# A decoder block on one core: the discarded squares of the FFN go to the room of q2, by halves

## The chip, the cores and the metric

The kernel runs on one core of a Trainium2 chip. The metric is device time in microseconds (us) for one execution of the whole program; the kernel before took 1054.63 us, the median of three runs (1053.6 to 1056.89). PE is the matmul engine, ACT the scalar engine, DVE the vector engine, POOL GpSimd, SP the engine that issues the DMAs.

## The reference

One decoder block on x of 8 batches x 256 tokens x 512: a state-space mixer (projections, a causal convolution, chunks of 64, gating, output projection), causal attention of 16 heads against a context of the same shape, and a feed-forward part (FFN), each behind a layer norm and added to the residual. The change is in the FFN, with two quantised linear layers:

```python
def simple_rms_norm(x, dim):
    rms = jnp.sqrt(jnp.mean(x * x, axis=-1, keepdims=True) + EPS_RMS)
    return x / rms * dim ** (-0.5)
def activation_quant(x):
    scale = 127.0 / jnp.clip(jnp.max(jnp.abs(x), axis=-1, keepdims=True), EPS_Q)
    return jnp.clip(jnp.round(x * scale), -128, 127) / scale
def bit_linear(x, w, b, dim_in):
    x_q = activation_quant(simple_rms_norm(x, dim_in))
    return jnp.einsum('bsd,od->bso', x_q, weight_quant(w)) + b
h = jax.nn.gelu(bit_linear(x, w1, b1, DIM), approximate=False)   # 512 -> 2048
return bit_linear(h, w2, b2, INNER)                               # 2048 -> 512
```

So each token's 2048 values behind the GELU need the sum of their squares and the maximum of their magnitudes before they can be requantised to whole numbers.

## The kernel before

**Batches and passes.** The program is unrolled over passes i = -1 to 9. In a pass each engine works through a list of steps written out by hand, in a fixed order. A step has a half: "M" is the mixer of batch i, "E" the early part of batch i + 1, "R" the rest (attention and FFN) of batch i - 1, "L" the last store of batch i - 2, "V" and "W" preparations of the weights. There are three lists per engine: the head for i below 1, the body for i = 1 to 7 (it runs the FFN of batches 0 to 6), and the tail for i = 8 and 9 (the FFN of batch 7, with no mixer beside it; called the drain below). Between engines everything is ordered by semaphores.

**The FFN of one tile.** A batch has two tiles of 128 tokens, t = 0 and 1. In order:
- DVE `quant_a`, `quant_b` (the centred row goes to `xc`, a tile of 128 x 512 f32, and its maximum and scale are found), ACT `quant` (scales `xc` in place), DVE `quant_c` (whole numbers to `qb`, bf16).
- PE `turn_q` transposes `qb`, ACT `turn_q` copies it out to `q1T`. PE `ffn_in` multiplies with w1 into four banks (line 965), DVE `ffn_in` moves these to `hb`, 128 x 2048 f32 (line 1236), ACT `gelu` works on four pieces of 512 (line 1438).
- ACT `gelu_sq` squares the four pieces and sums them by the accumulator output (line 1447). The squares themselves are never read: they all go to `xc`, and each square waits until the one before has written it. The sums go to `parts`.
- DVE `requant_a` takes the maxima of the four pieces (line 1242) and then, once all four squares are done (`g_sq`), adds up their sums (line 1246). POOL takes a root, DVE `requant_b` makes the scale (line 1184), ACT `requant` scales `hb` in two halves (line 1454), DVE `requant_c` writes whole numbers to `q2`, 128 x 2048 bf16, in two halves (line 1260).
- PE `ffn_out` transposes q2 in two halves of eight (line 973), ACT `ffn_out` copies each half to `q2T` (line 1459), PE multiplies with w2 (line 980), DVE adds the residual and stores (line 1268), SP writes to memory.

**Orders around the change.** ACT's body has, of these steps and their neighbours: `gelu 0`, a mixer square, `gelu_sq 0`, a mixer exponential, `requant 0`, `ffn_out 0`, ..., `gelu 1`, a mixer square, `gelu_sq 1`, `requant 1`, ..., `ffn_out 1`. ACT's tail has `gelu 0`, `gelu_sq 0`, `quant 1`, `turn_q 1`, `requant 0`, `gelu 1`, `gelu_sq 1`, `ffn_out 0`, `requant 1`, `ffn_out 1`. DVE's body has `requant_a 0`, a mixer step, `requant_b 0`, the mixer's `combine 2`, `requant_c 0`, `quant_b 1`, and later `requant_a 1`, the mixer's `sum`, `requant_b 1`, `requant_c 1`. DVE's tail has `quant_a 1`, `requant_a 0`, `quant_b 1`, `quant_c 1`, `requant_b 0`, `requant_c 0`, `ffn_in 1`, `requant_a 1`. PE's tail ends with `turn_q 1`, `ffn_in 1`, `ffn_out 0`, `ffn_out 1`.

**PE's zero matmuls.** Before PE fills a bank of psum it runs a number of matmuls of zeros into it (line 421), and only then waits for its data. The table FILL gives the number per step for batch 0, for batches 1 to 6 and for batch 7:

```python
('q2', 0, 0): (9, 16, 28),
('q2', 0, 1): (10, 5, 0),
('o', 0): (4, 9, 13),
```

**Room.** `xc` and `q2` are separate. `q2` holds 2048 bf16 values per partition, as many bytes as 1024 f32 values, twice what `xc` holds. Between PE's transposes of q2 for one tile and DVE's `requant_c` of the next nobody uses it.

Of the kernel before, what the change touches and what calls it, by code (L numbers as in the profile page):

```python
# [17 lines left out]
F32 = mybir.dt.float32  # L18
BF16 = mybir.dt.bfloat16
ACT = mybir.ActivationFunctionType  # L20
# [292 lines left out]
def wait(eng, signal, b, k=None):  # L313

    v = signal.value(b, k)
    if isinstance(v, int) and v <= 0:
        return
    eng.wait_ge(signal.sem, v)
# [119 lines left out]
def decoder_block(nc, x, ctx, ctxT, vectors, win_in, wout_in, w1_in, b1, w2_in, b2, out):  # L438
    B, T, H = x.shape
    NT = T // P  # L440
# [16 lines left out]
    with es:  # L457
        def sb(name, shape, dt=F32):
            return es.enter_context(nc.sbuf_tensor(name, shape, dt))

        def sig(name, per, unit=1):
            return Signal(es, nc, name, per, unit)
# [64 lines left out]
        hb = sb("hb", [P, INNER])  # L527
# [7 lines left out]
        prob = sb("prob", [P, 2, 3 * P])  # L535
        xc = sb("xc", [P, H])
        q2 = sb("q2", [P, INNER], BF16)
        qb = sb("qb", [P, H], BF16)
        q1T = sb("q1T", [P, KH, P], BF16)
        q2T = sb("q2T", [P, KI, P], BF16)  # L540
# [7 lines left out]
        parts = sb("parts", [P, NT, 2, 4])  # L548
# [17 lines left out]
        def uses(takes, halves):  # L566

            return lambda i: [(AHEAD[half], u) for half, step, n in phase(PE_ORDER, i) if half in halves
                              for u in takes.get(step, lambda n: [])(n)]

        M = Ring(es, nc, "psM", 3, uses(m_takes, "EM"), B, STEADY)
        R = Ring(es, nc, "psR", 4, uses(r_takes, "RL"), B, STEADY, [("S", 2 * p) for p in range(AH // 2)])
# [54 lines left out]
        g_sq, g_sum, g_var = sig("g_sq", 4 * NT), sig("g_sum", NT), sig("g_var", NT)  # L627
        qb_ready = sig("qb_ready", NT)
# [358 lines left out]
        def _(dve):  # L987
# [191 lines left out]
            def scale_of(b, t, amax, r, weight, ready, chain):  # L1179

                col = lambda n: pt[:, n, t:t + 1]
                chain.link(v.tensor_scalar(col(r + 2), amax, col(r), 1e-5, ALU.mult, ALU.max))
                chain.link(v.reciprocal(col(r + 4), col(r + 2)))
                v.tensor_scalar(col(r + 1), col(r), col(r + 4), 127.0, ALU.mult, ALU.mult).then_inc(ready.sem, 1)
                chain.link(v.tensor_scalar(col(r + 3), col(r + 2), wmean[:, weight:weight + 1], None, ALU.mult))

            def rest(step, n, b, chain):
                t = n
# [21 lines left out]
                                    ALU.add).then_inc(f_var.sem, 1)  # L1210
                if step == "quant_b":
                    if t:
                        wait(dve, g_sq, b, 4 * t)
                    else:
                        wait(dve, g_sq, b - 1)
                    v.tensor_scalar(xc[:, :], x2[:, t, :], mvp[:, t, 0:1], None, ALU.subtract).then_inc(xc_ready.sem, 1)
                    wait(dve, xc_ready, b, t + 1)
                    chain.link(v.tensor_reduce(pt[:, 4, t:t + 1], xc[:, :], AX.X, ALU.max, apply_absolute_value=True))
                    wait(dve, f_rstd, b, t + 1)
                    scale_of(b, t, pt[:, 4, t:t + 1], 8, 0, f_scale, chain)  # L1220
# [7 lines left out]
                if step == "ffn_in":  # L1228
# [4 lines left out]
                    for n in range(4):  # L1233
                        ps = R.wait_filled(dve, b, ("h1", t, n))
                        c = slice(512 * n, 512 * n + 512)
# [18 lines left out]
                if step == "requant_c":  # L1254
                    for n in range(2):
                        c = slice(1024 * n, 1024 * n + 1024)
# [24 lines left out]
            def half_out(b, n, chain):  # L1281
# [13 lines left out]
                v.tensor_tensor(x3, x3, x1[:, :, 256 * n:256 * n + 256], ALU.add).then_inc(x2_ready.sem, 1)  # L1295

            pipeline(dve, DVE_ORDER, mixer, rest, late, E=dve_e, M=dve_m, R=dve_r, L=dve_l)


        @block.scalar  # L1300
        def _(act):
            a_ = nc.scalar
# [100 lines left out]
            def rest(step, n, b, chain):  # L1403
                t = n
                if step == "turn_in":
                    for name, dst in (("qT", qT),):
                        for t in range(NT):
                            ps = R.wait_filled(act, b, (name, t))
                            i = a_.copy(dst[:, :, P * t:P * t + P], ps[:, :].rearrange("p (k n) -> p k n", k=KH))
                            R.drain(i, b, (name, t))  # L1410
                if step == "aexp":
                    R.wait_filled(act, b if n else b - 1, *(("PT", h % AH) for h in (2 * n - 2, 2 * n - 1)))
                    wait(act, max_ready, b, n + 1)
                    for h in (2 * n, 2 * n + 1):
                        ps = R.tile(b, ("S", h))
                        for t in range(NT):
                            i = a_.activation(prob[:, h % 2, P * t:P * t + P * (t + 1)], ps[:, P * t:P * t + P * (t + 1)],  # L1417
                                              ACT.Exp, bias=nb[:, h, t:t + 1], scale=1.0, accum_out=rs[:, h, t:t + 1])
                        R.drain(i, b, ("S", h))
                if step == "evac_p":  # L1420
                    for h in (2 * n, 2 * n + 1):
                        evac_probT(b, h)
                if step == "evac_o":
                    ps = O.wait_filled(act, b, ("OT", n))
                    if n >= 2:
                        O.wait_drained(act, b, ("T", n // 2 - 1))
                    O.drain(a_.copy(oT[n % 2], ps[:, 0:T]), b, ("OT", n))
                if step == "quant":
                    wait(act, f_scale, b, t + 1)
                    a_.activation(xc[:, :], xc[:, :], ACT.Identity, bias=magic_col[:, 0:1], scale=pt[:, 9, t:t + 1]).then_inc(f_magic.sem, 1)  # L1430
                if step == "turn_q":
                    ps = R.wait_filled(act, b, ("qb", t))
                    i = a_.copy(q1T[:, :, :].rearrange("p k n -> p (k n)"), ps[:, :].bitcast(BF16)[:, 0:H])  # L1433
                    R.drain(i, b, ("qb", t))
                if step == "gelu":
                    for n in range(4):
                        R.wait_drained(act, b, ("h1", t, n))
                        a_.activation(hb[:, 512 * n:512 * n + 512], hb[:, 512 * n:512 * n + 512],
                                      ACT.Gelu).then_inc(gelu_ready.sem, 1)
                if step == "gelu_sq":  # L1440
                    wait(act, qb_ready, b, t + 1)
                    for n in range(4):
                        c = slice(512 * n, 512 * n + 512)
                        wait(act, gelu_ready, b, 4 * t + n + 1)
                        if n:
                            wait(act, g_sq, b, 4 * t + n)
                        a_.activation(xc[:, :], hb[:, c], ACT.Square, accum_out=parts[:, t, 0, n:n + 1]  # L1447
                                      ).then_inc(g_sq.sem, 1)
                if step == "requant":
                    wait(act, g_sq, b, 4 * t + 4)  # L1450
                    wait(act, g_scale, b, t + 1)
                    for n in range(2):
                        c = slice(1024 * n, 1024 * n + 1024)
                        a_.activation(hb[:, c], hb[:, c], ACT.Identity, bias=magic_col[:, 0:1],
                                      scale=pt[:, 17, t:t + 1]).then_inc(g_magic.sem, 1)
                if step == "ffn_out":
                    for n in range(2):
                        ps = R.wait_filled(act, b, ("q2", t, n))
                        i = a_.copy(q2T[:, 8 * n:8 * n + 8, :].rearrange("p k n -> p (k n)"), ps[:, :].bitcast(BF16)[:, :])  # L1459
                        R.drain(i, b, ("q2", t, n))  # L1460

            def evac_probT(b, h):
                ps = R.wait_filled(act, b, ("PT", h))
                if h >= 4:
                    O.wait_filled(act, b, ("OT", h // 4 - 1))
                i = a_.copy(probT[h % 4], ps[:, 0:3 * P])  # L1466
                R.drain(i, b, ("PT", h))

            pipeline(act, ACT_ORDER, mixer, rest, late, E=act_e, M=act_m)


# [154 lines left out]
```

## Time and profile before

| | us |
|---|---|
| median of three runs | 1054.63 |
| lowest, highest | 1053.6, 1056.89 |
| the profiled execution, by its own time | 1058.66 |
| its span, first to last instruction | 1056.7 |
| PE, DVE, ACT busy | 981.4, 736.8, 718.7 |

The profile is of one execution. Times in it are microseconds from the first instruction. A row of the timeline is one instruction, or several alike merged (x16): its start, its duration, engine, line of the kernel, operation, output <- input, and in brackets the idle time of the engine just before it with the instruction that released it. Durations of neighbours can overlap. The granted clock of PE (PEclk) is a share of full speed, 2.4 GHz; 0.50 is 1.2 GHz. Over the span it was 0.989. Some matmul records are missing (x15 where the code has 16).

### The profile page before, as it was taken

The page shows a single profiled execution, that of the slowest core. Times are in us where ns is not written, and L with a number is a line of the kernel's source. Part 1 is how long each engine was busy: PE and PEld are TensorE (multiplying, and loading weights), DVE is VectorE, ACT ScalarE, POOL GpSimd, SP SyncE. Part 2 cuts the span into 40 slices and gives each one's busy share as a digit, 9 for nine tenths or more (in the row PEclk, how much of TensorE's full clock was granted, in tenths as well). Part 3 has the DMA queues.
Part 4 walks back from the last instruction along what each step waited for, and adds up shares of the span by engine and source line. Part 5 has one row for each costly group of instructions (what it writes and reads, how often), then busy time and mean ns, then how long its engine had stood idle before and what let it go on. Part 6 is the DMA issues. An engine that isn't in the chain of part 4 may idle for free. (4 is left out here: it accounts for less than half of the span.)

```text
span 1056.7 us, 20997 instructions
## 1 busy us (share of the span) xinstructions
PE 981.4 (93%) x7967; PEld 705.6 (67%) x7997; DVE 736.8 (70%) x1539; ACT 718.7 (68%) x1505; POOL 377.7 (36%) x306
## 2 busy tenths in 40 slices
PE   6997899999998999999998999999998999899857
PEld 4876487756775577666875577665876577675534
DVE  6777386876778676885868677785878666784354
ACT  2575287865888478873888468874878558874645
POOL 9265203740336303650237203660136303561010
PEclk9999999999999999999999999999999999999988
DMA  9447131120321022220313103320313002311000
GB/s 295 141 142 250 40 83 41 41 71 1 92 69 53 31 53 57 65 71 1 93 42 81 31 21 74 81 71 1 93 41 78 34 3 71 81 46 34 2 1 21
DMA packets 30820, 68.62 MB, mean 65 GB/s; under 512 B 5888, under 2 KB 10496, under 8 KB 30592
## 3 DMA queue, kind: packets, MB, share of 16 engines
q1 hardware_dynamic: 30720, 67.29, 22.8%
q8 instruction: 63, 1.03, 0.4%
q14 instruction: 37, 0.30, 0.1%
HBM read 62.56 MB, written 4.72 MB: 64 GB/s over the span
## 5 line engine op out<-in xcount | busy, mean ns | idle before, releaser
L769 PE MATMUL psM<-xT,winT 128*128 128x256 f32 (+1 forms) x1152 | 262.1, 381 | 4.4 <-ACT xT L1320 4.4
L1519 POOL TENSOR_TENSOR lring<-lring,tokc 128x1024 f32<-128x1024 f32 x64 | 126.5, 1976 | 371.7 <-ACT tokc L1367 231.4
L769 PEld LDWEIGHTS psM<-xT,winT 128*128 128x128 f32 (+1 forms) x1152 | 210.3, 187 | 43.6 <-issue 8.7
L1417 ACT ACTIVATE prob<-psR,nb 128x128 f32<-128x128 f32 (+1 forms) x256 | 104.3, 425 | 24.4 <-DVE nb L1278 18.3
L884 PE MATMUL psM<-woutT,gs 128*128 128x512 f32 x256 | 114.9, 602 | 1.0 <-POOL gs L1545 1.0
L421 PE MATMUL psM<-zero 128*128 128x256 bf16 x734 | 95.3, 279 | 9.8 <-POOL minus_half L1500 6.9
L1034 DVE TENSOR_TENSOR lring<-lring,gramd 128x1024 f32<-128x1024 f32 x64 | 83.7, 1320 | 14.4 <-ACT lring L1401 14.1
L421 PEld LDWEIGHTS psM<-zero 128*128 128x128 bf16 x734 | 70.5, 100 | 25.6 <-POOL minus_half L1500 6.8
L1023 DVE SCALAR_TENSOR_TENSOR xs<-psM,vec,xs 128x255 f32<-128x255 f32 (+2 forms) x192 | 82.2, 475 | 6.9 <-ACT xs L1337 4.4
L884 PEld LDWEIGHTS psM<-woutT,gs 128*128 128x128 f32 x256 | 48.5, 192 | 56.7 <-issue 54.7
L1508 POOL TENSOR_TENSOR pt<-pt,minus_half 128x1 f32<-128x1 f32 (+1 forms) x40 | 24.3, 609 | 169.6 <-DVE pt L1193 72.7
L1401 ACT ACTIVATE lring<-lring 128x1024 f32<-128x1024 f32 x64 | 67.7, 1062 | 25.2 <-DVE lring L1136 24.7
L1136 DVE TENSOR_SCALAR lring<-lring 128x1024 f32<-128x1024 f32 x64 | 45.5, 712 | 47.2 <-POOL lring L1519 46.9
L1277 DVE TENSOR_REDUCE nb<-psR 128x2 f32<-128x256 f32 x64 | 26.9, 421 | 72.3 <-PE psR L902 71.5
L807 PE MATMUL psM<-xbd,lring 128*64 128x32 f32 x2048 | 70.0, 224 | 5.8 <-DVE lring L1034 5.8
L807 PEld LDWEIGHTS psM<-xbd,lring 128*64 128x64 f32 x2048 | 66.6, 139 | 11.9 <-issue 10.0
L965 PE MATMUL psR<-w1T,q1T 128*128 128x512 bf16 x241 | 60.2, 403 | 8.6 <-ACT q1T L1433 8.2
L421 PE MATMUL psR<-zero 128*128 128x256 bf16 x462 | 65.2, 275 | 3.0 <-ACT prob L1417 2.9
L1466 ACT COPY att<-psR 128x384 f32<-128x384 f32 x128 | 54.5, 492 | 14.9 <-PE psR L910 13.9
L1337 ACT ACTIVATE xs<-psM,vec 128x256 f32<-128x256 f32 x64 | 32.6, 560 | 44.2 <-PE psM L769 44.0
L1545 POOL TENSOR_TENSOR gs<-xs,gs 128x512 f32<-128x512 f32 x32 | 42.0, 1313 | 50.4 <-issue 28.5
L902 PE MATMUL psR<-kq 32*128 32x128 f32 (+1 forms) x512 | 59.1, 348 | 0.0
(185 smaller groups left out, 1980.5 us busy)
## 6 DMA issues: line engine op xcount, KB each, us to landing
lring<-cum_rows SPq DMA_DIRECT2D x128, 256.0 KB, 4.7
x_in<-in_x_dram SPq DMA_DIRECT2D x8, 512.0 KB, 7.3
winT<-in_winT_dram SPq DMA_DIRECT2D x8, 512.0 KB, 8.4
kq<-in_ctxT_dram SPq DMA_DIRECT2D x8, 512.0 KB, 4.8
cx<-in_ctx_dram SPq DMA_DIRECT2D x8, 512.0 KB, 3.9
out_dram<-ot SPq DMA_DIRECT2D x16, 256.0 KB, 2.3
hb<-in_w1T_dram SPq DMA_DIRECT2D x8, 256.0 KB, 6.8
att<-in_w1T_dram SPq DMA_DIRECT2D x8, 256.0 KB, 5.8
```

The costliest lines, as they stand in the source:

```text
L421: pe.matmul(bank[:, 0:256], self.zeros[:, 0:P], self.zeros[:, :], start=True, stop=True, skip_group_check=True)
L769: ins = pe.matmul(ps[0:n, T * j:T * j + T], winT[:, k, c0:c0 + n], xT[:, k, :], start=(k == 0), stop=(k == KH - 1))
L807: ins = pe.matmul(ps[64 * a:64 * a + 64, :].rearrange("p (c n) -> p c n", c=2)[:, :, HP * h:HP * h + HP], lring[:, (NT * g + a) % NR, CH * ...
L884: ins = pe.matmul(ps[:, :], gs[:, k, P * n:P * n + P], woutT[:, k, :], start=(k == 0), stop=(k == CT - 1))
L902: ins = pe.matmul(R.tile(b, ("S", h))[:, o:o + P * (t + 1)], qT[r:r + AD, k, P * t:P * t + P], kT[r:r + AD, k, 0:P * (t + 1)], start=False ...
L965: ins = pe.matmul(ps[:, :], q1T[:, k, :], w1T[:, k, 512 * n:512 * n + 512], start=(k == 0), stop=(k == KH - 1))
L1023: last = v.scalar_tensor_tensor(out=acc[:, j, d:T], in0=ps[:, T * j:T * j + T - d], scalar=cw[:, kt, TAPS - 1 - d:TAPS - d], in1=acc[:, j, ...
L1034: v.tensor_tensor(t, t, gramd[:, a, :].unsqueeze(1).to_broadcast([P, HG, CH]), ALU.mult).then_inc(lm_ready.sem, 1)
L1401: a_.activation(t, t, ACT.Exp).then_inc(exp_ready.sem, 1)
L1417: i = a_.activation(prob[:, h % 2, P * t:P * t + P * (t + 1)], ps[:, P * t:P * t + P * (t + 1)], ACT.Exp, bias=nb[:, h, t:t + 1], scale=1. ...
L1466: i = a_.copy(probT[h % 4], ps[:, 0:3 * P])
L1519: g_.tensor_tensor(t, t, tokc[:, a, HG * g:HG * g + HG].unsqueeze(2).to_broadcast([P, HG, CH]), ALU.subtract).then_inc(diff_ready.sem, 1)
```

## The change

`gelu_sq` writes its unused squares to `q2` instead of `xc`: `q2` is seen as 1024 f32 values, and the pieces alternate between its two halves. A square therefore waits for the one two before it (n = 2 and 3), no longer for the one before it. Before the first of them ACT waits until PE has transposed the second half of the previous tile's q2 (`("q2", t - 1, 1)`, or that of the batch before), where it waited for `qb_ready`. `quant_b`, which writes `xc`, waits for the whole numbers of the tile before (`qb_ready`), no longer for its squares. No order of steps and no FILL count is altered.

```diff
--- before.py
+++ after.py
@@ -535,6 +535,7 @@
         prob = sb("prob", [P, 2, 3 * P])
         xc = sb("xc", [P, H])
         q2 = sb("q2", [P, INNER], BF16)
+        squares = q2[:, :].bitcast(F32)
         qb = sb("qb", [P, H], BF16)
         q1T = sb("q1T", [P, KH, P], BF16)
         q2T = sb("q2T", [P, KI, P], BF16)
@@ -1210,9 +1211,9 @@
                                     ALU.add).then_inc(f_var.sem, 1)
                 if step == "quant_b":
                     if t:
-                        wait(dve, g_sq, b, 4 * t)
+                        wait(dve, qb_ready, b, t)
                     else:
-                        wait(dve, g_sq, b - 1)
+                        wait(dve, qb_ready, b - 1)
                     v.tensor_scalar(xc[:, :], x2[:, t, :], mvp[:, t, 0:1], None, ALU.subtract).then_inc(xc_ready.sem, 1)
                     wait(dve, xc_ready, b, t + 1)
                     chain.link(v.tensor_reduce(pt[:, 4, t:t + 1], xc[:, :], AX.X, ALU.max, apply_absolute_value=True))
@@ -1438,13 +1439,13 @@
                         a_.activation(hb[:, 512 * n:512 * n + 512], hb[:, 512 * n:512 * n + 512],
                                       ACT.Gelu).then_inc(gelu_ready.sem, 1)
                 if step == "gelu_sq":
-                    wait(act, qb_ready, b, t + 1)
+                    R.wait_filled(act, b if t else b - 1, ("q2", t - 1 if t else NT - 1, 1))
                     for n in range(4):
                         c = slice(512 * n, 512 * n + 512)
                         wait(act, gelu_ready, b, 4 * t + n + 1)
-                        if n:
-                            wait(act, g_sq, b, 4 * t + n)
-                        a_.activation(xc[:, :], hb[:, c], ACT.Square, accum_out=parts[:, t, 0, n:n + 1]
+                        if n >= 2:
+                            wait(act, g_sq, b, 4 * t + n - 1)
+                        a_.activation(squares[:, 512 * (n % 2):512 * (n % 2) + 512], hb[:, c], ACT.Square, accum_out=parts[:, t, 0, n:n + 1]
                                       ).then_inc(g_sq.sem, 1)
                 if step == "requant":
                     wait(act, g_sq, b, 4 * t + 4)
```

## Rows read from the trace of the kernel before

**Rows 1.** The page's part 1: busy us (share of the span) and instructions.

```profile
PE 981.4 (93%) x7967; PEld 705.6 (67%) x7997; DVE 736.8 (70%) x1539; ACT 718.7 (68%) x1505; POOL 377.7 (36%) x306
```

**Rows 2.** Timeline of ACT, batch 3 tile 0: start, us, engine, line, op, idle.

```profile
568.93 0.61 ACT L1447 ACTIVATE xc<-hb 128x512 f32<-128x512 f32 x1
569.45 0.19 ACT L1447 ACTIVATION_READ_ACCUMULATOR xc<-hb 128x1 f32 x1
...
571.36 0.63 ACT L1447 ACTIVATE xc<-hb 128x512 f32<-128x512 f32 x1
...
574.36 2.36 ACT L1454 ACTIVATE hb<-hb,magic_col,pt 128x1024 f32<-128x1024 f32 x2
```

**Rows 3.** Timeline of ACT, the exponentials of the attention, batch 4.

```profile
629.51 0.19 ACT L1417 ACTIVATION_READ_ACCUMULATOR prob<-psR,nb 128x1 f32 x1
629.60 0.47 ACT L1417 ACTIVATE prob<-psR,nb 128x256 f32<-128x256 f32 x1
```

**Rows 4.** Timeline of DVE, batch 3 tile 0.

```profile
569.80 2.46 DVE L1242 TENSOR_REDUCE parts<-hb 128x1 f32<-128x512 f32 x4
...
572.29 0.16 DVE L1246 TENSOR_REDUCE pt<-parts 128x1 f32<-128x4 f32 x1
...
573.90 0.21 DVE L1184 TENSOR_SCALAR pt<-pt 128x1 f32<-128x1 f32 x1
...
575.62 0.69 DVE L1260 TENSOR_SCALAR q<-hb 128x1024 bf16<-128x1024 f32 x1
...
576.75 0.69 DVE L1260 TENSOR_SCALAR q<-hb 128x1024 bf16<-128x1024 f32 x1 [0.44 <-ACT hb L1454]
```

**Rows 5.** Timeline of PE, batch 3 tile 0.

```profile
576.37 0.62 PE L973 MATMUL psR<-ident,q 128*128 128x128 bf16 x8 [1.22 <-DVE q L1260]
576.82 0.71 PE L421 MATMUL psR<-zero 128*128 128x256 bf16 x5
577.50 0.62 PE L973 MATMUL psR<-ident,q 128*128 128x128 bf16 x8
```

**Rows 6.** Timeline of ACT, batch 3 tile 1, the requantisation.

```profile
600.61 2.37 ACT L1454 ACTIVATE hb<-hb,magic_col,pt 128x1024 f32<-128x1024 f32 x2 [3.93 <-DVE pt L1184]
```

**Rows 7.** Timeline of DVE, batch 0 tile 0.

```profile
209.19 0.16 DVE L1246 TENSOR_REDUCE pt<-parts 128x1 f32<-128x4 f32 x1 [0.17 <-ACT xc L1447]
```

**Rows 8.** Timeline of ACT, the drain (batch 7, both tiles).

```profile
1025.30 0.61 ACT L1447 ACTIVATE xc<-hb 128x512 f32<-128x512 f32 x1
...
1028.00 0.63 ACT L1447 ACTIVATE xc<-hb 128x512 f32<-128x512 f32 x1
...
1040.38 0.61 ACT L1447 ACTIVATE xc<-hb 128x512 f32<-128x512 f32 x1
...
1043.44 1.90 ACT L1459 COPY q2T<-psR 128x1024 bf16<-128x1024 bf16 x2
```

**Rows 9.** Timeline of DVE, the drain, tile 0.

```profile
1025.65 2.45 DVE L1242 TENSOR_REDUCE parts<-hb 128x1 f32<-128x512 f32 x4
...
1028.83 0.16 DVE L1246 TENSOR_REDUCE pt<-parts 128x1 f32<-128x4 f32 x1 [0.72 <-ACT xc L1447]
```

**Rows 10.** Timeline of PE, the drain, tile 1.

```profile
1041.92 1.06 PE L973 MATMUL psR<-ident,q 128*128 128x128 bf16 x16
1042.81 1.58 PE L421 MATMUL psR<-zero 128*128 128x256 bf16 x13
1044.71 3.40 PE L980 MATMUL psR<-w2T,q2T 128*128 128x512 bf16 x15 [0.32 <-ACT q2T L1459]
```

**Rows 11.** Windows: stretch, its us, busy us (instructions) per engine, PEclk, DMA share, GB/s.

```profile
920.70:924.00 3.30, 2.40 (x6) 1.02 (x8) 2.43 (x4) 3.20 (x4) 3.07 (x2) 0.50 0.29 66
```

**Rows 12.** Timeline of PE, the two slow first FFN matmul groups.

```profile
920.06 0.40 PE L957 MATMUL psR<-ident,qb 128*128 128x128 bf16 x4 [1.83 <-DVE qb L1227]
921.60 4.61 PE L965 MATMUL psR<-w1T,q1T 128*128 128x512 bf16 x15 [1.15 <-ACT q1T L1433]
...
1018.10 5.83 PE L965 MATMUL psR<-w1T,q1T 128*128 128x512 bf16 x15 [1.15 <-ACT q1T L1433]
```

## What the change should do to the time, step by step

> **What bounds the kernel now.** I read first the shares of the page: PE is busy 93% of the span, ACT 68%, DVE 70% [rows 1]. So time taken off ACT shows in the end only where PE, or the DVE work that PE waits for, is waiting for ACT at that moment. PE's share also holds matmuls on zeros (line 421), whose counts are written out by hand. They run ahead of the real wait, so an earlier release is worth at most the idle time left behind them.
>
> Then the timeline of ACT, because the change is four instructions of ACT per tile (128 tokens; 8 x 2 = 16 tiles). The squares start 0.81 us apart on average, (571.36 - 568.93) / 3, though each holds the engine 0.61 to 0.63 us and its accumulator read 0.19 us more, overlapping [rows 2]: each waits until the one before has written the shared `xc`. Then, beside it, DVE and PE for tile 0 of a middle batch [rows 4, 5]; these rows stand nearly alike in batches 1 to 5. Then what ACT waits for in tile 1 [rows 6], batch 0 [rows 7], and the drain, in which only the FFN of batch 7 is left and no mixer work covers anything [rows 8 to 10].
>
> **The change, part by part.**
> *Pitch of the squares.* An accumulating activation with no such wait behind it lets its successor start 0.09 us after its read starts (629.51 to 629.60) [rows 3]. A square's read starts 0.52 us in (568.93 to 569.45) [rows 2], so the pitch without a wait is 0.61 to 0.62 us; I take 0.62. The wait that stays looks back two squares, and at 0.62 us each that one has been over for some 0.4 us. Three distances go from 2.43 us to 1.86: 0.57 us a tile, 9.1 us of ACT over 16 tiles. Bounds: 0 (the accumulator orders them anyway) and 3 x (0.81 - 0.52) = 0.87 us (reads free). The Trainium skill (ScalarE: Activation LUTs, "What ACT_TABLE_LOAD costs") lets back-to-back ACTIVATEs overlap by about 93 ns; by that alone, with reads that cost nothing, the pitch is 0.52 us and the sum below would be 0.3 us lower. The rows with a read in between decide for 0.62.
>
> *Body, tile 0, batches 1 to 5.* Behind the squares ACT does an exponential and then the requantisation (574.36) [rows 2] without idle time. Shifted 0.57 us it would start at 573.79, but its scale is made by DVE until 573.90 + 0.21 = 574.11, and DVE isn't held by ACT: it reads the sums at 572.29, straight behind its own four reductions (569.80 + 2.46 = 572.26), with no idle time [rows 4]. So requantisation starts at about 574.15, 0.21 us earlier. The first half of q2 gains nothing: DVE comes to it at 575.62 out of `combine`, without idle time [rows 4], and PE's 1.22 us of idle time ahead of its transposes stays [rows 5]. The second half did wait 0.44 us for ACT (576.75) and comes 0.21 us earlier [rows 4]. PE transposes it at 577.50; its five zero matmuls from 576.82 on (256 columns at 2.4 GHz, 0.107 us each) end at 577.36, so PE gains 0.14 us [rows 5]. From there PE runs without idle time, and the DVE and POOL work that feeds it hangs on the same second half, so the 0.14 us stays. Five batches: 0.70 us. Batch 0: DVE waits 0.17 us for the squares [rows 7], and that reaches PE's first transposes: 0.17 us. Batch 6, whose steps lie at other distances: 0, at most 0.14. Sum of the body: -0.87 us.
>
> *Body, tile 1.* ACT's requantisation waits 3.93 us for its scale [rows 6], whose DVE instruction stands in DVE's order behind the mixer's `sum`, which waits for PE. 0.57 us less of squares is more idle time there: 0.
>
> *The waits that change.* `quant_b` on DVE no longer waits for the squares but for DVE's own earlier `qb`. In all passes that run the FFN `requant_a`, which waits for the same squares, stands before it on DVE: 0. `gelu_sq` now waits for PE's transposes of the previous tile's q2. In the body ACT's own `ffn_out` of that tile, which waits for just these, comes earlier in ACT's order: 0 in those 14 tiles and in tile 0 of the drain. In tile 1 of the drain it does not: there the order has `gelu_sq 1` ahead of `ffn_out 0`. So this wait has one place.
>
> *Drain, tile 0.* DVE idles 0.72 us for the squares (1028.83) and all that follows, PE's work of tile 1 too, hangs on it [rows 8, 9]. The last square starts at 1028.00, 2.70 us after the first (one distance is longer here). With 1.86 us DVE could read the sums 0.84 us earlier, at 1027.99; its own reductions are over at 1025.65 + 2.45 = 1028.10, so it starts at about 1028.13: -0.70 us. If the odd extra 0.27 us stays, -0.57.
>
> *Drain, tile 1.* The squares start at 1040.38 [rows 8]. PE at that time runs 28 zero matmuls, then the 16 transposes of tile 0's q2, which end at 1041.92 + 1.06 = 1042.98 [rows 10]. They must be over before the first square may write q2: start at about 1043.03, 2.65 us later; less 0.57 us of pitch the squares end 2.08 us later than now. Queued behind them on ACT are the two copies of q2T (1043.44) [rows 8] that PE's output matmuls wait for (1044.71) [rows 10], and tile 1's requantisation, whose scale needs the squares' sums too. Both ways to the end shift alike: +2.08 us. PE's 13 zero matmuls in between hide nothing of it, they are over before.
>
> Sum: -0.87 - 0.70 + 2.08 = **+0.5 us**. The profiled execution took 1058.66 us (span 1056.7 and 1.96 around it), 4.0 us over the median of 1054.63; the same difference on the median gives **1055.1 us**, no change that can be told. About 0.3%, 3.2 us, is what a measurement of this kernel can tell from none.
>
> **The rivals.**
> 1. *The clock falls in the drain (slower).* In the new order PE is idle from the end of the 13 zero matmuls (1042.81 + 1.58 - 0.70 = 1043.7) until the first copy of q2T is done (now 1044.71 - 1043.44 = 1.27 us after its start at the latest; then 1043.44 + 1.38 + 1.27 = 1046.1), up to 2.4 us instead of 0.32 [rows 8, 10]. Behind a stretch with idle times of 1.83 and 1.15 us the granted clock was 0.50, the level of 1.2 GHz [rows 11, 12]. 15 matmuls of this size then took 4.61 us, in the drain 5.83 [rows 12], against 3.40 [rows 10]. Against it: idle times of 1.22 us in the body were followed by full-speed transposes, and work stands close around the new gap. One group of output matmuls at the low level costs 1.2 to 2.4 us: 1056.3 to 1057.5, still within 0.3%. Both groups, 2 x 2.4: 1059.9 us, slower; from the second group on it decides. The Trainium skill (TensorE: Matmul & The Clock Gate, "What's actually happening") calls the throttled state the default, which activity releases; by it the new gap speaks against the change.
> 2. *ACT is on the path in the body too (faster).* If q2's first half came 0.57 us earlier in each of seven passes, 4.0 us would go in place of 0.87: 1055.1 - 3.1 = 1052.0, and with tile 1 as well 1048.0. For it: no idle time on ACT between squares and requantisation. Against: DVE's rows at 572.29 and 575.62 [rows 4] and the 3.93 us [rows 6].
> 3. *The new wait doesn't bite.* If PE were done with q2 before the squares start, tile 1 of the drain would give -0.57 in place of +2.08: 1052.5 us. PE's records would have to be displaced by 2.6 us.
> 4. *The pitch stays.* If accumulating squares don't come closer, nothing is gained and the wait costs its full 2.65 us: 1057.3 us.
>
> **How the numbers follow.** Forecast 0.60, its own range 1053.9 to 1056.5; clock low for one group 0.10, for both 0.10; ACT on the path 0.07; no bite 0.06; pitch stays 0.07. Faster by over 0.3% (below 1051.5): about half of rival 2 and some scatter of the medians, 0.08. Slower (over 1057.8): rival 1 with both groups, and the upper ends of its single group and of rival 4, 0.14. Within: 0.78. The three runs shown spread over 3.3 us. The range, 1052.0 to 1058.4, takes in rival 2's smaller gain, rivals 3 and 4 and the single group.
>
> **What would show it.** Right: squares 0.62 us apart; DVE's read of the sums without idle time in tile 0 of the body, PE's 1.22 us before the first transposes unchanged; in the drain the first square of tile 1 directly behind PE's 16 transposes, some 2.7 us after the last GELU, and PE idle about 2 us before the first output matmuls. Wrong: passes of the body shorter by more than 0.3 us each, a first square of that tile that doesn't wait, or a drain that grows by much more than 1.4 us from its GELUs of tile 0 to the end.

## The result, and the profile after

The changed kernel took 1058.12 us (median of 22 executions, 1054.94 to 1061.26), the kernel before 1055.32 us (22 executions beside it, 1052.94 to 1057.6). The ratio is 1.0029, with a 95% interval of 1.0019 to 1.0038: about 3 us slower. The forecast had called it "no change that can be told", and this interval leaves 1 out. Two later measurements of the same changed kernel gave 1.0033 and 1.0023 (below). The time lies inside the range that was given (1052.0 to 1058.4), but outside the forecast's own range (1053.9 to 1056.5): what came was not the forecast but the first rival, the clock falling for one group of matmuls in the drain. Set beside the kernel before as measured here, the forecast's +0.5 us would have been 1055.8. One execution of e12 below ran at a mean granted clock of 0.599 and took 1574.25 us; it is left out of that kernel's ratio and median.

The profiled execution of the changed kernel took 1059.59 us, its span 1057.7, with a granted clock of 0.985 over the span (before 0.989). Line numbers are one higher than before from the new view of `q2` on. Page, part 1:

```profile
PE 988.0 (93%) x7997; PEld 707.3 (67%) x7997; DVE 736.3 (70%) x1539; ACT 714.5 (68%) x1505; POOL 377.9 (36%) x306
```

ACT is busy 4.2 us less and PE 6.6 us more than in [rows 1]. Thirty matmul records were missing then and none now, so not all of PE's increase is time. The timeline shows which part is.

ACT, batch 3 tile 0 (start, duration, engine, line, operation, idle time before it), with the requantisation of tile 1 as the last row:

```profile
568.09 0.62 ACT L1448 ACTIVATE q<-hb 128x512 f32<-128x512 f32 x1
568.61 0.19 ACT L1448 ACTIVATION_READ_ACCUMULATOR q<-hb 128x1 f32 x1
568.70 0.61 ACT L1448 ACTIVATE q<-hb 128x512 f32<-128x512 f32 x1
...
569.93 0.61 ACT L1448 ACTIVATE q<-hb 128x512 f32<-128x512 f32 x1
...
573.36 2.37 ACT L1455 ACTIVATE hb<-hb,magic_col,pt 128x1024 f32<-128x1024 f32 x2 [0.35 <-DVE pt L1185]
...
599.62 2.37 ACT L1455 ACTIVATE hb<-hb,magic_col,pt 128x1024 f32<-128x1024 f32 x2 [4.54 <-DVE pt L1185]
```

The squares stand (569.93 - 568.09) / 3 = 0.61 us apart where [rows 2] had 0.81. The requantisation now waits 0.35 us for its scale, and in tile 1 it waits 4.54 us in place of 3.93 [rows 6]: the 0.6 us taken from the squares of tile 1 became idle time of ACT, all of it.

DVE, the same tile:

```profile
571.45 0.16 DVE L1247 TENSOR_REDUCE pt<-parts 128x1 f32<-128x4 f32 x1
...
574.75 0.69 DVE L1261 TENSOR_SCALAR q<-hb 128x1024 bf16<-128x1024 f32 x1
575.76 0.69 DVE L1261 TENSOR_SCALAR q<-hb 128x1024 bf16<-128x1024 f32 x1 [0.33 <-ACT hb L1455]
```

PE, the same tile:

```profile
575.49 0.62 PE L974 MATMUL psR<-ident,q 128*128 128x128 bf16 x8 [1.19 <-DVE q L1261]
575.95 0.71 PE L421 MATMUL psR<-zero 128*128 128x256 bf16 x5
576.51 0.62 PE L974 MATMUL psR<-ident,q 128*128 128x128 bf16 x8
```

DVE reads the sums and makes the first half of q2 without idle time, as before [rows 4], and PE's idle time ahead of the first transposes is 1.19 us for 1.22 [rows 5]. Only the second half comes earlier: 1.02 us behind the first, before 1.13. So by these rows a pass of the body is some 0.11 us shorter, and no more.

The drain is where the time went. ACT:

```profile
1022.76 0.61 ACT L1448 ACTIVATE q<-hb 128x512 f32<-128x512 f32 x1
...
1024.60 0.61 ACT L1448 ACTIVATE q<-hb 128x512 f32<-128x512 f32 x1
...
1037.06 0.63 ACT L1439 ACTIVATE hb<-hb 128x512 f32<-128x512 f32 x1 [0.23 <-DVE hb L1237]
1040.22 0.63 ACT L1448 ACTIVATE q<-hb 128x512 f32<-128x512 f32 x1 [2.53 <-PE psR L974]
...
1042.08 0.61 ACT L1448 ACTIVATE q<-hb 128x512 f32<-128x512 f32 x1
1042.69 1.90 ACT L1460 COPY q2T<-psR 128x1024 bf16<-128x1024 bf16 x2
```

DVE, the drain's tile 0, its four reductions and its read of the sums:

```profile
1023.12 2.46 DVE L1243 TENSOR_REDUCE parts<-hb 128x1 f32<-128x512 f32 x4
1025.61 0.16 DVE L1247 TENSOR_REDUCE pt<-parts 128x1 f32<-128x4 f32 x1
```

PE, the drain:

```profile
1015.01 6.40 PE L966 MATMUL psR<-w1T,q1T 128*128 128x512 bf16 x16 [0.77 <-ACT q1T L1434]
...
1030.94 5.30 PE L966 MATMUL psR<-w1T,q1T 128*128 128x512 bf16 x16
1036.08 3.22 PE L421 MATMUL psR<-zero 128*128 128x256 bf16 x28
1039.13 1.06 PE L974 MATMUL psR<-ident,q 128*128 128x128 bf16 x16
1040.03 1.58 PE L421 MATMUL psR<-zero 128*128 128x256 bf16 x13
1043.73 5.31 PE L981 MATMUL psR<-w2T,q2T 128*128 128x512 bf16 x16 [2.12 <-ACT q2T L1460]
...
1050.80 3.61 PE L981 MATMUL psR<-w2T,q2T 128*128 128x512 bf16 x16 [0.75 <-ACT q2T L1460]
```

Two things differ from [rows 8, 10]. The first square of tile 1 waited 2.53 us for PE's 16 transposes, which end at 1039.13 + 1.06 = 1040.19. And PE, whose 13 zero matmuls are over by 1041.6, stood idle 2.12 us where it had 0.32, and then needed 5.31 us for 16 output matmuls, where 15 of them took 3.40. The windows of PE's idle time, of the start of that group and of the last group (stretch, us, busy us and instructions of PE, PEld, DVE, ACT, POOL, granted clock, DMA share, GB/s) say why:

```profile
1041.70:1043.60 1.90, 0.00 (x0) 0.00 (x0) 0.38 (x3) 1.90 (x6) 0.15 (x1) 1.00 0.00 0
1043.75:1046.00 2.25, 2.25 (x8) 0.91 (x9) 0.71 (x4) 2.05 (x3) 0.25 (x1) 0.68 0.00 0
...
1050.80:1054.40 3.60, 3.60 (x16) 1.46 (x16) 0.00 (x0) 0.77 (x1) 0.00 (x0) 1.00 0.16 63
```

The clock still was at 2.4 GHz in the idle time, stood at 1.2 GHz for part of the group (0.68 is a mean of the two levels) and was back at full speed for the last group.

### The profile page after: what moved, and what is told of

Read it like the earlier page. It is cut to its first block, busy times and chain, and to the rows that moved or that the text cites. A ratio compares the mean times of both kernels' runs of the same rounds, so it can differ in the third digit from the quotient of the medians.

```text
span 1057.7 us, 21010 instructions
## 1 busy us (share of the span) xinstructions
PE 988.0 (93%) x7997; PEld 707.3 (67%) x7997; DVE 736.3 (70%) x1539; ACT 714.5 (68%) x1505; POOL 377.9 (36%) x306
## 4 chain that ended last, share of the span: by engine, by line
PE 73%; DVE 12%; ACT 5%; issue 4%; POOL 3%; DMA 3%; SPq 1%; ACTq 0%; POOLq 0%; DVEq 0%
PE psM L770 23%; PE psM L885 11%; PE psR L981 6%; PE psR L903 5%; PE psM L808 4%; PE psR L966 4%; PE psR L911 4%; DMA lring<-cum_rows 3%; PE psR L421 2%; PE psO L923 2%; PE psM L421 2%; DVE parts L1243 2%; DVE lring L1035 2%; PE psR L896 2%; POOL lring L1520 1%
## 5 line engine op out<-in xcount | busy, mean ns | idle before, releaser
L421 PE MATMUL psM<-zero 128*128 128x256 bf16 x734 | 95.7, 280 | 8.6 <-POOL minus_half L1501 6.9
L966 PE MATMUL psR<-w1T,q1T 128*128 128x512 bf16 x256 | 63.0, 400 | 6.1 <-ACT q1T L1434 6.1
L981 PE MATMUL psR<-w2T,q2T 128*128 128x512 bf16 x256 | 59.6, 387 | 3.5 <-ACT q2T L1460 2.9
L1455 ACT ACTIVATE hb<-hb,magic_col,pt 128x1024 f32<-128x1024 f32 x32 | 38.0, 1234 | 34.2 <-DVE pt L1185 34.2
```

Of the source, the lines that this page charges most:

```text
L421: pe.matmul(bank[:, 0:256], self.zeros[:, 0:P], self.zeros[:, :], start=True, stop=True, skip_group_check=True)
L966: ins = pe.matmul(ps[:, :], q1T[:, k, :], w1T[:, k, 512 * n:512 * n + 512], start=(k == 0), stop=(k == KH - 1))
L981: ins = pe.matmul(ps[:, :], q2T[:, k, :], w2T[:, k, :], start=(k == 0), stop=(k == KI - 1))
```

## The experiments

The theory going in: the changed kernel's loss lies in the drain's last tile alone, 2.1 us as a wait and the rest as the clock that falls behind PE's longer idle time, while the body gains about 1 us. The main rivals: the body loses too, or the loss hangs on where the squares are written.

To compare the traces I measured the drain in each from the start of the first square of tile 0 to the start of DVE's last instruction, which adds the residual (line 1268). One term in it swings on its own: PE's 16 matmuls `ffn_in` of tile 1, which come behind 7.3 to 8.0 us of idle time, four transposes and six zero matmuls, take between 4.14 and 5.37 us, in old and new kernels alike. With that term taken off:

| kernel | drain, us | `ffn_in` 1 | rest | idle before first output group | that group |
|---|---|---|---|---|---|
| before | 28.21 | 4.87 | 23.34 | 0.32 | 3.40 x15 |
| body only (e2) | 28.09 | 5.01 | 23.08 | 0.32 | 3.40 x15 |
| fills moved alone (e8) | 27.99 | 4.62 | 23.37 | 0.42 | 3.63 x16 |
| last tile only (e1) | 29.53 | 4.14 | 25.39 | 2.35 | 3.40 x15 |
| changed | 31.69 | 5.30 | 26.39 | 2.12 | 5.31 x16 |
| changed again (e5) | 31.21 | 4.82 | 26.39 | 2.12 | 5.31 x16 |
| changed, third (e10) | 31.54 | 5.15 | 26.39 | 2.35 | 5.09 x15 |
| both tiles of the drain (e9) | 30.92 | 4.53 | 26.39 | 2.51 | 4.93 x15 |
| room without pitch (e6) | 31.47 | 4.41 | 27.06 | 2.73 | 4.96 x16 |
| gap filled (e3) | 30.06 | 5.37 | 24.69 | 0.17 | 3.40 x15 |
| gap filled again (e11) | 29.24 | 4.54 | 24.70 | 0.17 | 3.40 x15 |
| last tile elsewhere (e7) | 27.67 | 5.27 | 22.40 | none | 3.62 x16 |
| transposes first (e4) | 27.28 | 5.21 | 22.07 | none | 3.40 x15 |
| transposes first again (e12) | 26.81 | 4.75 | 22.06 | none | 3.40 x15 |

The column "rest" repeats to 0.01 us between the traces of one kernel, and what the drain costs can be read from it. A group of x15 or x16 differs by 0.22 us through one missing record only, so only differences beyond that count in the last column.

Ahead of this stretch stands another such term, in the whole times but not in the table: `ffn_in` of tile 0 in batch 7 takes 3.40 us in the traces of e1, e9 and e11 and 4.93 to 6.40 us in the other eleven. The squares of batch 7 start 92.3 to 92.5 us behind those of batch 6 in these three, 94.3 to 95.7 us in the others.

**e1, e2, e9: the change cut into its parts.** One condition chooses which tiles have the new squares: `b == 7 and t == 1` in e1, `b < 7` in e2, `b == 7` in e9. In e2 and e9 the wait of `quant_b` goes with it.

```diff
-                    wait(act, qb_ready, b, t + 1)
+                    halves = <condition>
+                    if halves:
+                        R.wait_filled(act, b if t else b - 1, ("q2", t - 1 if t else NT - 1, 1))
+                    else:
+                        wait(act, qb_ready, b, t + 1)
...
-                        if n:
-                            wait(act, g_sq, b, 4 * t + n)
+                        if n >= (2 if halves else 1):
+                            wait(act, g_sq, b, 4 * t + n - (1 if halves else 0))
```

> Only the squares of the last tile (batch 7, tile 1) go to q2 by halves; the other 15 tiles are as before. Theory A (the new wait delays the last tile by 2.08 us, and the gap it opens on PE lets the clock fall for the first output matmuls, another 1.7 us, 5.3 instead of 3.6 us for 16 matmuls): +3.8 us against before, 1.0036. Theory B (the wait alone, no clock): +2.1 us, 1.0020. Theory C (the loss is not in the drain but spread over the body): 0.

> The squares of batches 0 to 6 go to q2 by halves, those of batch 7 to xc as before. Theory A: the body gives 0.9 us as in the sum, -0.9 us against before, 0.9992; the second eight transposes of q2 of tile 0 start about 1.03 us behind the first eight instead of 1.13. Theory B (ACT is on the path more often than the sum says): -2 us or more, 0.998. Theory C: +1 to +3 us.

> Both tiles of batch 7 go to q2 by halves, batches 0 to 6 to xc as before. What is open: e1 (last tile alone) cost 2.0 us, the body alone gave 1.4, and yet the changed kernel costs 3.0 to 3.5, with the granted clock at 0.987 or less in 14 of 22 executions, where e1 had it in 1 of 12. Theory A (tile 0's saving brings PE's gap nearer to the slow first matmuls of the last tile, so the clock falls again in it): +1.5 us and the fall, together 1.0025 to 1.0035, 16 output matmuls take over 4.9 us in the profile and the clock lies at 0.988 or less in most executions. Theory B (the pieces add up, and the clock is scatter): +1.4 us, 1.0013, clock as before.

Measured against the kernel before: e1 1.0019 (1.0002 to 1.0035), e2 0.9987 (0.9972 to 1.0003), e9 1.0027 (1.0015 to 1.0039). In microseconds: +2.0, -1.4, +2.8, beside +2.05, -1.0 (from the body's traces, below) and +3.05 (26.39 - 23.34) by the traces. So the loss is the drain's. The body gains about 1 us by the traces; e2's interval takes in 1, and it can't tell the 0.9 us of the sum from the 2 us of the other theory. In e9 one half of theory A came and the other did not: the group took 4.93 us, but the granted clock of the span was at 0.988 or less in 1 of 12 executions, not in most.

ACT and PE of e1, first ACT:

```profile
1037.03 0.63 ACT L1452 ACTIVATE q<-hb 128x512 f32<-128x512 f32 x1 [2.15 <-PE psR L974]
```

```profile
1015.28 3.40 PE L966 MATMUL psR<-w1T,q1T 128*128 128x512 bf16 x15 [0.98 <-ACT q1T L1434]
...
1036.83 1.58 PE L421 MATMUL psR<-zero 128*128 128x256 bf16 x13
...
1040.77 3.40 PE L981 MATMUL psR<-w2T,q2T 128*128 128x512 bf16 x15 [2.35 <-ACT q2T L1464]
```

PE of e9:

```profile
1037.55 1.58 PE L421 MATMUL psR<-zero 128*128 128x256 bf16 x13
...
1041.64 4.93 PE L981 MATMUL psR<-w2T,q2T 128*128 128x512 bf16 x15 [2.51 <-ACT q2T L1464]
```

Windows, as above, of the start of the output group, first of e1 (granted clock 1.00), then of e9 (0.50):

```profile
1040.80:1043.00 2.20, 2.20 (x11) 1.02 (x11) 0.71 (x4) 2.00 (x3) 0.01 (x1) 1.00 0.00 0
...
1041.70:1044.00 2.30, 2.30 (x6) 0.86 (x6) 0.58 (x4) 2.09 (x3) 0.00 (x0) 0.50 0.00 0
```

The wait alone, in e1, cost 25.39 - 23.34 = 2.05 us, where 2.08 had been worked out. The clock didn't fall in that profiled execution, in spite of 2.35 us of idle time, and that was not expected. Its twelve times fall into two groups: seven with a mean clock of 0.992 to 0.994 took 1053.72 to 1056.5 us (mean 1054.8), five with 0.989 or less took 1058.6 to 1060.55 us (mean 1059.5), and none lies between. The profiled one (1054.58) belongs to the first group. The longest of the 35 executions of the kernel before was 1057.9. That e1 too loses the clock behind its idle time in some executions is possible and not shown: only one has a trace, and the 4.7 us between the groups are more than the 1.7 us that this group costs. At least a part of them must lie elsewhere, and the traced execution is one of the three with `ffn_in 0` at 3.40 us.

**e3 and e11: the idle time filled, the wait left.** Twenty more zero matmuls ahead of the output group of tile 0 in batch 7, on the changed kernel; they end before ACT's copy is done.

```diff
-    ('o', 0): (4, 9, 13),
+    ('o', 0): (4, 9, 33),
```

> The changed kernel with 33 instead of 13 zero matmuls ahead of the output matmuls of batch 7's first tile: 20 x 0.107 = 2.14 us of work in PE's gap of 2.12 us. Theory A: the clock does not fall there, 16 output matmuls take 3.6 us, and the time is 1 to 2 us below the changed kernel: 1.0010 to 1.0020 against before. Theory B (clock plays no part): as the changed kernel, 1.0029.

> 33 instead of 13 zero matmuls in PE's gap, now beside the changed kernel on one chip. Theory A (the clock costs 1.7 us in the gap's wake): 1.4 to 2 us below the changed kernel. Theory B (clock plays no part): within 0.5 us of it.

Measured: 1.0013 (0.9998 to 1.0029) and 1.0012 (0.9997 to 1.0027), 1.4 and 1.3 us where the terms, 1.36 in the drain and -1.0 in the body, give 0.4; both intervals hold that. e11 lies 1.5 us below e10, the changed kernel beside it, by the medians and 1.2 us by the ratios, where 1.4 to 2 us had been expected; their intervals overlap, so it is the traces that settle it. PE of e3, its idle time and the group behind it:

```profile
1037.98 3.77 PE L421 MATMUL psR<-zero 128*128 128x256 bf16 x33
1041.91 3.40 PE L981 MATMUL psR<-w2T,q2T 128*128 128x512 bf16 x15 [0.17 <-issue]
```

The rest of the drain falls from 26.39 to 24.69 and 24.70: 1.70 us. That is the clock's part by itself. Both kernels have the same squares, waits and copies, ACT's first copy of q2T starts 2.46 to 2.47 us after the first square of that tile in both, and only PE's idle time ahead of the group differs. From the first copy to the end e3 takes 10.07 us, just as the kernel before, and the changed kernel 11.76. What is left against before, 24.70 - 23.34 = 1.36 us, is the forecast's own sum for the drain, -0.70 + 2.08 = 1.38.

**e4 and e12: the wait removed by moving zeros.** On the changed kernel the 28 zero matmuls ahead of PE's transposes of tile 0's q2 are cut to 2, and 36 stand behind the transposes.

```diff
-    ('o', 0): (4, 9, 13),
+    ('o', 0): (4, 9, 36),
-    ('q2', 0, 0): (9, 16, 28),
+    ('q2', 0, 0): (9, 16, 2),
```

> The changed kernel with 26 of the 28 zero matmuls ahead of batch 7's first transposes of q2 moved behind them (2 and 36 ahead of the output matmuls, from 28 and 13, three less in all): PE ends these transposes at about 1037.3 us of the changed kernel's trace, before the squares of the last tile can start (1037.6), so the new wait costs nothing. Theory A: the last tile gains its 0.57 us, the sum is -0.9 - 0.7 - 0.6 = -2.1 us against before, 0.9980. Theory B (the delay comes from something else than this wait): 1.002 or more.

> The version that may beat both: 2 and 36 zero matmuls in place of 28 and 13. From its first run (0.9987, 0.9971 to 1.0003) and the sum (0.9980): 0.9985, and 4 to 5 us below the changed kernel.

Measured: 0.9987 (0.9971 to 1.0003), median 1053.69; then 0.9979 (0.9963 to 0.9994), median 1053.02 beside 1054.84 of the kernel before. The second is 2.2 us by its ratio, and its interval leaves 1 out by little; it is 4.6 us below e10 by the ratios, as expected. The trace of e12, ACT first:

```profile
1035.69 0.61 ACT L1448 ACTIVATE q<-hb 128x512 f32<-128x512 f32 x1
```

```profile
1034.16 0.38 PE L421 MATMUL psR<-zero 128*128 128x256 bf16 x2
1034.38 1.06 PE L974 MATMUL psR<-ident,q 128*128 128x128 bf16 x16
1035.28 4.09 PE L421 MATMUL psR<-zero 128*128 128x256 bf16 x36
1039.42 3.40 PE L981 MATMUL psR<-w2T,q2T 128*128 128x512 bf16 x15
```

The transposes are over at 1034.38 + 1.06 = 1035.44, ahead of the last GELU's end, and the square starts at 1035.69 without waiting. PE doesn't idle before its output group. The rest of the drain is 22.06 us: 1.28 less than before, the two tiles' saved pitch. This version is clearly faster than the changed kernel, and than the kernel before by e12's interval, while e4's still takes in 1.

**e8: the moved zeros alone**, with the squares of the kernel before.

```diff
-    ('o', 0): (4, 9, 13),
+    ('o', 0): (4, 9, 36),
-    ('q2', 0, 0): (9, 16, 28),
+    ('q2', 0, 0): (9, 16, 2),
```

> The kernel before with the zero matmuls moved as in e4 (2 and 36 in place of 28 and 13 around batch 7's first transposes of q2); the squares are as before. Theory A: the copies of q2T stand behind the squares on ACT anyway, so PE's output matmuls start when they did: 1.0000. If it is under 0.999, part of e4's time is owed to the moved matmuls and not to the removed wait.

Measured: 1.0009 (0.9995 to 1.0023), and 23.37 us in the table against 23.34. So the two FILL counts give nothing by themselves; e4's and e12's gain comes from the squares.

**e7: the last tile's squares written elsewhere.** On the changed kernel, tile 1 of batch 7 alternates between `xc` and the mixer's `ysq`, both free by then, so the squares stay 0.61 us apart but don't wait for q2. FILL is as it was.

```diff
-                    R.wait_filled(act, b if t else b - 1, ("q2", t - 1 if t else NT - 1, 1))
+                    free = b == 7 and t == 1
+                    if free:
+                        wait(act, qb_ready, b, t + 1)
+                        M.wait_filled(act, b, "SS")
+                    else:
+                        R.wait_filled(act, b if t else b - 1, ("q2", t - 1 if t else NT - 1, 1))
...
-                        a_.activation(squares[:, 512 * (n % 2):512 * (n % 2) + 512], ...
+                        a_.activation((xc, ysq)[n % 2][:, :] if free else squares[...], ...
```

> The changed kernel, but the last tile (batch 7, tile 1) squares by turns into xc and into the mixer's ysq, which nobody uses any more then, so that it keeps the pitch and loses the wait. Zero matmuls as they were. Theory A: -0.6 to -1.2 us in the body, -0.6 in the drain's tile 0, -0.57 in its tile 1: 0.9980 against before. Theory B (the loss isn't this wait): 1.001 or more.

Measured: 0.9995 (0.998 to 1.001), which is neither theory's figure; the interval just reaches theory A's 0.9980. The trace decides. ACT of e7:

```profile
1036.10 0.61 ACT L1453 ACTIVATE xc<-hb 128x512 f32<-128x512 f32 x1
1036.71 0.62 ACT L1453 ACTIVATE ysq<-hb 128x512 f32<-128x512 f32 x1
```

No wait, no idle time of PE, full clock: 22.40 us in the table. This names the cause from the other side: with the new pitch kept in both tiles, only the wait for PE's transposes makes the drain longer. It is 0.34 us more than e4 and e12, behind the first copy (10.42 us to the end, 10.09 there).

**e6: the room without the pitch.** The changed kernel, but each square waits for the one before.

```diff
-                        if n >= 2:
-                            wait(act, g_sq, b, 4 * t + n - 1)
+                        if n:
+                            wait(act, g_sq, b, 4 * t + n)
```

> The squares go to q2 by halves, but each waits for the one before it, as they did in xc: only the room and its wait are changed, the squares stay 0.81 us apart. Theory A: the last tile costs the whole 2.65 us, nothing is given back: 1.0025, and with the clock 1.004; the second eight transposes in the body stand 1.13 us behind the first. Theory B (the pitch is worth nothing anywhere): as the changed kernel. PE's idle time ahead of the mixer's F 1 matmuls, 0.9 us before and 0.75 us in all kernels with the new squares: 0.9 if it hangs on the pitch, 0.75 if on the room.

Measured: 1.0048 (1.003 to 1.0065). ACT of e6, the squares of batch 3, and its second-half transposes on PE:

```profile
569.90 0.61 ACT L1448 ACTIVATE q<-hb 128x512 f32<-128x512 f32 x1
...
570.70 0.63 ACT L1448 ACTIVATE q<-hb 128x512 f32<-128x512 f32 x1
```

```profile
577.34 0.62 PE L974 MATMUL psR<-ident,q 128*128 128x128 bf16 x8 [1.22 <-DVE q L1261]
...
578.47 0.62 PE L974 MATMUL psR<-ident,q 128*128 128x128 bf16 x8
```

The pitch is 0.80 us again and the second transposes are 1.13 us behind the first again, as in [rows 2, 5]. So it is the wait for the square just before that set the old pitch, not the place where it writes, and the body's 0.11 us a pass come from the pitch. The room alone is all loss: 27.06 us in the table, 3.72 more than before, the low clock's part included. The expectation's last question stays open: PE's idle time ahead of the mixer's F matmuls scatters in batches 2 to 5 from 0.65 to 1.78 us in the kernels with the old body and from 0.62 to 1.70 with the new, and is 0.63 to 1.33 in e6.

**e5 and e10: the changed kernel twice more**, unaltered.

> The changed kernel once more, on the same chip as the next three. Theory A (wait 2.08 us in the drain, less 0.6 us in tile 0 of the drain and 0.6 to 1.2 us in the body, plus a fall of the clock behind PE's gap in part of the executions): 1.0010 to 1.0030. Theory B (no clock): 1.0005 to 1.0010.

> The changed kernel on the same chip as the other three, as their yardstick: 1.0030. Theory A: the first 16 output matmuls of the drain take 4.9 us or more in the profile, 3.6 in theory B.

Measured: 1.0033 (1.0018 to 1.0048) and 1.0023 (1.001 to 1.0037). The output group took 5.31 us again, and 5.09 for 15. Over all executions the mean clock of the span was at most 0.987 in 14 of 22, 2 of 7 and 6 of 12 of the changed kernel, against 0 of 35, 2 of 24 and 0 of 35 of the kernel before beside e1, e5 and e10. This is no evidence for the output group, though: it was so in 20 of 71 executions of e2, e3, e4, e7, e11 and e12 too, which have the new body and no such idle time, and in 1 of 12 each of e1, e8 and e9, which have the old body. A low mean clock goes with the new body, and where its stretches lie in those executions is not known.

## Why the prediction was right or wrong

- **The pitch.** 0.62 us was taken, 0.61 came. The wait two squares back never held.
- **The body.** Five passes of 0.14 us, 0.17 in batch 0 and nothing in tile 1 had been worked out, 0.87 us in all. The second half came 0.11 us sooner in a pass, DVE's read of the sums in batch 0 lost its idle time, and tile 1 gave nothing. From the squares of batch 0 to those of batch 5 the new body takes 1.0 us less (601.65 us on average over nine traces, 602.63 over the five with the old pitch in the body, e6 among them). The rows account for 0.17 + 4 x 0.11 = 0.6 us of it, and single traces scatter by over 1 us. The step held in its mechanism; its size is known to some tenths of a us only.
- **Drain, tile 0.** -0.70 us had been worked out. DVE's read of the sums stood 3.53 us after the first square [rows 8, 9] and now stands 2.85 after it (1022.76 to 1025.61), straight behind its own reductions: -0.68.
- **Drain, tile 1.** From the last GELU's start to the first square it was 0.53 us and is 3.16, +2.63 where 2.65 had been worked out; the squares then give 0.59 back. Together 2.04 for the 2.08 of the sum.
- **The step that failed** is the one in the sum that priced PE's work behind the wait as a pure shift: "Both ways to the end shift alike: +2.08 us." PE's idle time of 2.1 to 2.5 us ahead of the output group, itself foreseen, brought the low clock for that group, and from the first copy to the end 11.76 us passed instead of 10.07: 1.69 us that the forecast had at nothing. The prediction's own sign of being wrong, a drain that grows by much more than 1.4 us, came: it grew by 3.05. The first rival had it, at 1.2 to 2.4 us for one group, with a chance of 0.10 (0.20 with its second form). That the time still fell into the wide range is owed to this rival's place in it, not to the sum. Its second group stayed at full clock (3.61 us). The evidence was in the rows: [rows 10] had the group with 0.32 us of idle time ahead of it, and [rows 12] had groups of 4.61 and 5.83 us, the first behind idle times of 1.83 and 1.15 us. I weighed the full-speed transposes behind the body's 1.22 us against them, which is half the new idle time. A chance of 0.20 was too low. But the length of the idle time alone does not decide it: ahead of the mixer's F 2 behind `ffn_in 0` of batch 1 PE idles 1.87 to 2.50 us in all fourteen traces, and only in e4 did the granted clock leave 1.00 there (0.74 from 322 to 325 us and 0.69 from 325 to 328). The Trainium skill (TensorE: Matmul & The Clock Gate, "What's actually happening") has the throttled clock as the state that PE comes back to when idle. The prediction named that page against the change. Five traces here agree in that direction, with 4.93 to 5.31 us for the group; the sixth with such idle time, e1's, kept full speed with 3.40 us.
- **The rivals that fell.** ACT on the path in the body: PE's 1.19 us ahead of the first transposes stayed. The wait that doesn't bite: it bit for 2.5 us in each of the changed kernel's traces. The pitch that stays: it went, and e6 shows what would have been, 1.6 us by the ratios more than the changed kernel run beside it, with overlapping intervals, and 0.67 us more in the drain's trace.

The measured terms add up to +3.05 in the drain (26.39 - 23.34) and -1.0 in the body: +2.05 us. The three measurements gave ratios of 1.0023 to 1.0033, 2.4 to 3.5 us. The difference of 0.4 to 1.4 us isn't placed; 2.05 us lies inside all three intervals, at the edge of two, whose lower ends are 1.1 to 2.0 us. The same sum falls short of the whole times by 0.9 to 1.4 us in e3, e4, e7 and e11 as well, which have the new body and no such idle time; it meets those of e2 and e12 to 0.1 us and of e1 and e9, with the old body, to 0.2. So a part of what the body gives may be lost again outside the stretches measured here, but no trace shows where.

**Still open** is why e1's trace kept the clock behind 2.35 us of idle time while five traces with 2.12 to 2.73 us lost it. e1 and e9 differ in the squares of the drain's tile 0 alone; their idle times are 2.35 and 2.51 us. The batch 1 idle times above, with full speed behind them in thirteen of fourteen traces, are open in the same way. The Trainium skill (the same section) says that the hardware's looks at PE's activity are not tied to the kernel's start, so that the same code meets them at other places from run to run. e1's two groups of times and the 4.14 to 5.37 us of `ffn_in` 1 fit that, but no run here moved such a look by itself.

## What to carry to other kernels

A room that is free in the steady order of steps need not be free in the order of the drain: read each order list for who stands ahead of the new wait, since fourteen tiles together gained 1 us here and one tile lost 2 by its wait and 1.7 by the clock. Price idle time ahead of a matmul group twice, once as a shift and once as a low clock that may come behind it. Where counts of filler matmuls are written by hand, a new wait asks for them to be moved: the same change with two counts altered (e12) was 2 us faster than the kernel before (0.9979, 0.9963 to 0.9994), not 3 slower.

## What the runs showed of the hardware that was not expected

- One piece of idle time on PE, 2.12 us, cost 1.7 us more than itself: 16 matmuls of 512 columns in 5.31 us, with a mean granted clock of 0.68 over their first 2.25 us. Filling it with 20 zero matmuls of 256 columns, of use to nobody, got all of that back. Idle times of 1.87 to 2.50 us in the body were followed by full speed in thirteen of fourteen traces.
- A wait of ACT for its own instruction just before costs 0.19 us each time: accumulating squares of 512 stand 0.61 us apart without it and 0.80 to 0.81 with it, wherever they write.
- `ffn_in` 1 took 4.14 to 5.37 us in fourteen traces with nothing altered before it that explains the order; differences of a drain under 1.2 us can't be read from totals unless that group is taken off. `ffn_in` 0 just before it swings more, 3.40 to 6.40 us.
